# One kernel, one change: how a transposed layer norm reaches TensorE in the last tiles

### What does this kernel compute?

```python
# block 0
h = LN(x); p = h @ w_in + b_in                       # 96 -> 192
local = depthwise_conv3x3(p)
mixed = 0.25 * (ema_lr + ema_rl + ema_tb + ema_bt)(local) + local
x = x + LN(mixed) @ w_out + b_out
x = x + gelu(LN(x) @ w1 + b1) @ w2 + b2              # 96 -> 384 -> 96
# block 1
xn = LN(x); u = xn @ Wu + bu; g = sigmoid(xn @ Wg + bg)
h = 0
for _ in range(8): h = g * (h @ A) + (1 - g) * u
x = x + h
x = x + gelu(LN(x) @ mlp_w1 + mlp_b1) @ mlp_w2 + mlp_b2   # this LN is "LN4"
```

### What was edited?

Four things are changed. The store of a turned tile to DRAM is one DMA of whole rows where it was four, and the read back is three DMAs where it was one; the store of y comes behind these reads in SyncE's order. LN4 of tile 6 no longer goes through DRAM: TensorE transposes it in iteration 7 into bank 7, ScalarE makes the high part and a copy, and GpSimd the low part from that copy, both still in iteration 7. In iteration 8 TensorE's order is new: the first third of m1, the transposes of the last tile's h, the rest of m1, eight products of m2, the last tile's LN4 transposes, the last four products of m2. The last tile's LN4 is normalized as three quarters on ScalarE and one on VectorE, where it was two and two, and on ScalarE it now comes after the third gelu.

```diff
...
+def ln4_moved(t):
+    return 0 <= t < TILES - 2
+def ln4_beside(t):
+    return t == TILES - 2
...
         xt3, xt4 = sb("xt3", TILE), sb("xt4", TILE)
-        moved3, moved4 = (nc.dram_tensor(f"moved{k}", (D, TILE), F32, kind="Internal").ap() for k in (3, 4))
+        moved3, moved4 = (nc.dram_tensor(f"moved{k}", (P, CHUNKS * D), F32, kind="Internal").ap() for k in (3, 4))
         hid1 = sb("hid1", HJ * TILE)
...
             "gu_ready", "step_done", "hs_first", "q_ready", "hs_step", "h8_ready", "trh_done", "x4_ready",
-            "bn4_step", "var4_ready", "ln4_step", "xn4_ready", "x4b_ready", "tr4_done", "x4_split", "x4_lo",
+            "bn4_step", "var4_ready", "ln4_step", "xn4_ready", "x4b_ready", "tr4_done", "x4_copied", "x4_split", "x4_lo",
             "hid1_psum", "gelu1_done", "m2_done", "y_ready", "y_stored")}
...
                 sp.wait_ge(s[done], a + 1)
-                wait(sp, s[loaded], 16 * a)
-                to = moved.rearrange("(b j) (g n) -> g j b n", b=3, g=4)
-                for g in range(4):
-                    sp.dma_start(to[g], blocks[32 * g:32 * (g + 1), :].rearrange("j (b n) -> j b n", b=3))\
-                      .then_inc(s[stored], 16)
+                wait(sp, s[loaded], 48 * a)
+                sp.dma_start(moved, blocks[:, :]).then_inc(s[stored], 16)
...
-                sp.wait_ge(s[stored], 64 * (a + 1))
+                sp.wait_ge(s[stored], 16 * (a + 1))
                 wait(sp, s[free], count)
-                sp.dma_start(xt[0:D, :], moved).then_inc(s[loaded], 16)
+                for b in range(3):
+                    sp.dma_start(xt[32 * b:32 * (b + 1), :].rearrange("j (g n) -> j g n", g=4),
+                                 moved.rearrange("(g j) (b n) -> b j g n", g=4, b=3)[b]).then_inc(s[loaded], 16)
...
                     store_blocks(blocks3, moved3, "blocks3_done", "moved3_stored", "xt3_loaded", n - VIA_DRAM)
-                if tile_known(p):
-                    store_y(p)
-                if tile_known(m) and not is_last(m):
+                if ln4_moved(m):
                     store_blocks(blocks4, moved4, "blocks4_done", "moved4_stored", "xt4_loaded", m)
...
                     load_moved(xt3, moved3, "moved3_stored", "xt3_loaded", "x3_lo", n if n > VIA_DRAM else 0, n - VIA_DRAM)
-                if tile_known(m) and not is_last(m):
+                if ln4_moved(m):
                     load_moved(xt4, moved4, "moved4_stored", "xt4_loaded", "x4_lo", m, m)
+                if tile_known(p):
+                    store_y(p)
             store_y(TILES - 2)
...
                 f, c, m, u = i + 1, i, i - 1, i - 2
-                if tile_known(u) and not is_last(u):
+                if ln4_moved(u):
                     pool.wait_ge(s["x4_split"], u + 1)
...
                     add_row(x4b[m % 2][:, :], x4[:, :], rows[:, 2 * D:3 * D], s["x4b_ready"])
+                if ln4_beside(m):
+                    pool.wait_ge(s["x4_copied"], 1)
+                    pool.wait_ge(s["x4_split"], m + 1)
+                    pool.wait_ge(s["hid1_psum"], 3 * m)
+                    split_low(xl4, xt4, xh4).then_inc(s["x4_lo"], 1)
                 ln3_std(i + 3)
...
                     else:
-                        act.wait_ge(s["xt3_loaded"], 16 * (f - VIA_DRAM + 1))
+                        act.wait_ge(s["xt3_loaded"], 48 * (f - VIA_DRAM + 1))
                         act.activation(in_place(xh3), landed(xt3), ACT.Copy).then_inc(s["x3_split"], 1)
...
                     act.wait_ge(s["x4_ready"], x4_count(m))
-                    wait(act, s["blocks4_done"], m)
+                    wait(act, s["blocks4_done"], min(m, TILES - 2))
                     if is_last(m):
-                        scale_rows(xn4, x4, rs4, s["xn4_ready"], range(2))
+                        act.wait_ge(s["tr4_done"], 1)
+                        scale_rows(xn4, x4, rs4, s["xn4_ready"], range(3))
+                    elif ln4_beside(m):
+                        scale_rows(xn4, x4, rs4, s["xn4_ready"])
                     else:
...
             def split4(u):
-                if tile_known(u) and not is_last(u):
-                    act.wait_ge(s["xt4_loaded"], 16 * (u + 1))
+                if ln4_moved(u):
+                    act.wait_ge(s["xt4_loaded"], 48 * (u + 1))
                     wait(act, s["x4_lo"], u)
...
                 gelu(1)
-                normalize4(m)
+                if not is_last(m):
+                    normalize4(m)
                 gelu(2)
                 evac_gu(f)
+                if ln4_beside(m):
+                    act.wait_ge(s["tr4_done"], 1)
+                    act.wait_ge(s["x4_lo"], m)
+                    act.wait_ge(s["hid1_psum"], 3 * m)
+                    act.activation(xh4[0:D, :], bank[7][0:D, :], ACT.Copy).then_inc(s["x4_split"], 1)
+                    act.activation(xt4[0:D, :], bank[7][0:D, :], ACT.Copy).then_inc(s["x4_copied"], 1)
                 if is_last(m):
+                    normalize4(m)
                     wait(act, s["x4_lo"], m)
...
                     for h in range(2):
-                        act.wait_ge(s["tr4_done"], 1 + h)
+                        act.wait_ge(s["tr4_done"], 2 + h)
                         act.activation(xh4[0:D, half(h)], last_bank(h)[0:D, half(0)], ACT.Copy)\
...
                     dve.wait_ge(s["xn3_ready"], 4 * n + 4)
-                    wait(dve, s["moved3_stored"], 64 * (n - VIA_DRAM))
+                    wait(dve, s["moved3_stored"], 16 * (n - VIA_DRAM))
                     dve.transpose(blocks3[:, :], xn3[:, :]).then_inc(s["blocks3_done"], 1)
...
             def turn_blocks4(m):
-                if tile_known(m) and not is_last(m):
+                if ln4_moved(m):
                     dve.wait_ge(s["xn4_ready"], 4 * m + 4)
-                    wait(dve, s["moved4_stored"], 64 * m)
+                    wait(dve, s["moved4_stored"], 16 * m)
                     dve.transpose(blocks4[:, :], xn4[:, :]).then_inc(s["blocks4_done"], 1)
...
                 dve.wait_ge(s["ln4_step"], m + 1)
-                dve.wait_ge(s["blocks4_done"], m)
+                dve.wait_ge(s["tr4_done"], 1)
                 dve.wait_ge(s["x4_lo"], m)
-                for k in (2, 3):
+                for k in (3,):
                     dve.tensor_scalar(xn4[:, k * D:(k + 1) * D], x4[:, k * D:(k + 1) * D], rs4[:, k:k + 1], None,
...
                 pe.wait_ge(s["xn4_ready"], 4 * m + 4)
+                if ln4_beside(m):
+                    pe.wait_ge(s["gelu1_done"], 3 * (m - 1) + 1)
+                    transposes(bank[7], xn4, s["tr4_done"])
+                    return
                 pe.wait_ge(s["x4_ready"], x4_count(m))
...
                             pe.wait_ge(s["x4_split"], g + 1)
+                            if ln4_beside(g):
+                                pe.wait_ge(s["x4_copied"], 1)
                         w = slice(P * j, P * (j + 1))
...
                 m2(p, 10, 11)
+                if is_last(m):
+                    m1(0)
+                    h_transposes(m)
+                    m1(1)
+                    m1(2)
+                    m2(g, *range(8))
+                    ln4_transposes(m)
+                    m2(g, *range(8, 12))
+                    return
                 h_transposes(m)
...
                     gu(f, 1)
+                if ln4_beside(m):
+                    ln4_transposes(m)
                 for h in range(2):
...
                     m2(g, 6 + h)
-                if is_last(m):
-                    ln4_transposes(m)
-                    m2(g, 8, 9, 10, 11)
```

### What did one profiled run look like?

One profiled execution on the slowest core, in us unless ns is written; L12 is line 12 of the kernel. 1 busy time (PEld: TensorE's weight loads), 2 busy tenths in 40 slices (PEclk: granted clock), 3 DMA queues, 4 the chain that ended last, 5 costly groups with the idle time before them and its releaser, 6 DMA issues.

```text
span 236.9 us, 4147 instructions
## 1 busy us (share of the span) xinstructions
PE 224.4 (95%) x1328; PEld 184.7 (78%) x1328; DVE 184.3 (78%) x464; ACT 136.8 (58%) x307; POOL 149.0 (63%) x179
## 2 busy tenths in 40 slices
PE   8999788999999999999999999999899999998894
PEld 6696657798988888878886886888688776887694
DVE  7699999999999998972579877796778676677321
ACT  5667784969687757574724837364454625340421
POOL 6464796879898878597676627558492909272500
PEclk9999999999999999999999999999999999999679
DMA  3951000000000000000000140504233231212101
GB/s 106 242 155 33 1 0 0 4 0 3 0 1 0 4 0 0 3 0 0 3 0 1 23 114 8 125 1 103 66 94 74 68 102 33 66 36 66 33 17 51
DMA packets 12358, 9.70 MB, mean 41 GB/s; under 512 B 1489, under 2 KB 10929, under 8 KB 12337
## 3 DMA queue, kind: packets, MB, share of 16 engines
q1 hardware_dynamic: 12048, 9.36, 14.9%
q10 hardware_dynamic: 288, 0.09, 0.2%
HBM read 5.51 MB, written 3.93 MB: 40 GB/s over the span
## 4 chain that ended last, share of the span: by engine, by line
PE 46%; issue 22%; POOL 17%; DVE 12%; ACT 2%; POOLq 0%; DVEq 0%; ACTq 0%
PE bank L1507 7%; PE pM L1333 7%; POOL xl L550 6%; POOL hs L557 5%; DVE cA L1048 4%; POOL rs L417 3%; PE pM L1669 3%; DVE cB L1048 2%; PE bank L1550 2%; POOL x4b L428 2%; PE bank L1254 2%; PE bank L1382 2%; PE bank L1449 2%; PE bank L1555 2%; PE pA L1420 2%
## 5 line engine op out<-in xcount | busy, mean ns | idle before, releaser
L1048 DVE SCALAR_TENSOR_TENSOR cA<-pA,cols,cA 128x528 f32<-128x528 f32 x54 | 40.6, 753 | 0.2
L417 POOL TENSOR_TENSOR rs<-var,power 128x4 f32<-128x4 f32 x32 | 32.5, 1016 | 13.0 <-DVE var L939 12.5
L550 POOL TENSOR_TENSOR xl<-xt,xh 96x512 fp32r<-96x512 f32 x12 | 15.3, 1279 | 31.8 <-ACT xh L877 31.8
L1669 PEld LDWEIGHTS pM<-w,hid 128*128 128x128 f32 x192 | 31.5, 202 | 4.6
L1333 PEld LDWEIGHTS pM<-w,hid 128*128 128x128 f32 x192 | 28.4, 191 | 5.7 <-issue 1.0
L1669 PE MATMUL pM<-w,hid 128*128 128x96 f32 x192 | 30.4, 279 | 0.0
L1128 DVE SCALAR_TENSOR_TENSOR q<-th,bank 96x256 f32<-96x256 f32 x48 | 19.2, 412 | 12.9 <-PE bank L1382 12.8
L1333 PE MATMUL pM<-w,hid 128*128 128x96 f32 x192 | 28.9, 266 | 0.0
L1382 PE MATMUL pA<-q,a_half 96*96 96x256 f32 x96 | 27.0, 380 | 0.2 <-DVE q L1128 0.2
L1048 DVE SCALAR_TENSOR_TENSOR cB<-bank,cols,cB 128x256 f32<-128x256 f32 x56 | 26.3, 470 | 0.0
L1507 PE MATMUL bank<-local,mix 128*128 128x384 f32 x64 | 24.8, 497 | 0.1
(11 more groups left out here) (246 smaller groups left out, 605.1 us busy)
## 6 DMA issues: line engine op xcount, KB each, us to landing
moved<-blocks SPq DMA_DIRECT2D x48, 48.0 KB, 1.7
xt<-moved SPq DMA_DIRECT2D x12, 192.0 KB, 2.4
x_all<-in_x SPq DMA_DIRECT2D x8, 192.0 KB, 2.8
out<-y SPq DMA_DIRECT2D x7, 192.0 KB, 2.0
w<-in_w SPq DMA_DIRECT2D x1, 480.0 KB, 5.8
w<-in_w SPq DMA_DIRECT2D x1, 336.0 KB, 3.5
mix<-in_mix SPq DMA_DIRECT2D x1, 256.0 KB, 3.8
out<-y SPq DMA_DIRECT2D x2, 96.0 KB, 2.1
```

The lines of the kernel that those rows point to most:

```text
L417: pool.tensor_tensor(rs[:, :], var[:, :], power[:, :], ALU.pow).then_inc(step, 1)
L550: return pool.tensor_tensor(in_place(lo), landed(v), in_place(hi).bitcast(F32), ALU.subtract)
L1048: dve.scalar_tensor_tensor(out=acc, in0=src, scalar=col(f"k{'AB'[grp]}{k}"), in1=acc, op0=ALU.mult, op1=ALU.add).then_inc(s["conv_step"], 1)
L1669: last = pe.matmul(dst, hid1[:, j * TILE + k * P:j * TILE + (k + 1) * P], wc1("m2", j * D, (j + 1) * D), start=j == 0 and (k == 0 if whole ...
```

### What were the times without the change?

| | |
|---|---|
| runs (3), median | 239.33 us (237.86 to 239.82) |
| profiled execution | 238.78 us, its span 236.9 us |
| busy: PE, DVE, POOL, ACT | 224.4, 184.3, 149.0, 136.8 us |
| one write of turned blocks to DRAM, one read back: issue to landing (median) | 1.7 us, 2.4 us |
| low part of a tile on POOL (L550), high part on ACT (L877) | 1279 ns, 631 ns |
| reciprocal deviation of LN4 on POOL (L417) | 1016 ns |

### What did the forecast say?

TensorE was taken to set the end in iteration 8. Waits of 1.9 us and 3.2 us of clock, 5.1 less 1.1 for transposes and new waiting, gave about 4 us: 235.3 us, range 233.0 to 238.3.

### Did it help?

The kernel now needs 3.6% less time.

| kernel | median us (runs) | ratio to before, same chip (95% interval) |
|---|---|---|
| before | 239.53 (237.86 to 239.82, 4) | |
| changed | 230.37 (229.89 to 231.90, 4) | 0.9642 (0.9578 to 0.9707) |

The change takes 9.2 us off; 4.0 us were forecast. The profiled execution of the changed kernel took 230.03 us, its span is 228.2 us against 236.9 us. Lines of code have other numbers in it: the recurrence is L1407 (was L1382), m2 L1700 (was L1669), m1 L1676, L1677 and L1682 (were L1645, L1646 and L1651).

What follows compares the result with a forecast made beforehand.

Steps and rivals of the forecast that it cites:

- The step that failed: In the earlier tiles' DRAM path: one write saves three issues, three reads add two; counted as nothing, give or take 1 us.
- one sum of waits, 3.0 us for the low part: In the earlier tiles, three TensorE waits for the low part were said to sum to 3.0 us.
- Tile 6 on TensorE: Iterations 7 and 8: without tile 6's DRAM trip, waits and low clock go; 5.1 less 1.1, about 4 us gained.
- two waits of 1.9 us gone: Iteration 8: TensorE's waits for tile 6's high part (1.31 us) and low part (0.63 us) go, 1.9 us.
- half of 6.45 us of low clock back: Iteration 8: with no long gap ahead, TensorE's 6.45 us of work runs at full clock, giving back 3.2 us.
- 0.72 us for the transposes: A cost against the gain: four transposes, at most 0.72 us.
- The new waiting: A cost, estimated at about 0.4 us: waiting for the last tile's LN4, which starts behind a third of m1.
- The rival: Three reads land 0.6 us later, TensorE waits in six tiles (3.8 us), clock still falls; 242.2 us; slower by over 1%: 0.05.

### Why was the prediction wrong?

The prediction was 235.3 us, in a range of 233.0 to 238.3; 230.37 us were measured.

**The main cause of the outcome.** The larger part of the gain is the way through DRAM of the tiles that LN3 and LN4 turn. With that path alone, one write and three reads in place of four writes and one read and y's store behind them, the kernel took 232.38 us and the kernel before 237.96 beside it, a ratio of 0.9759. What makes it shorter is one write in place of four: with the write cut into four issues of the same rows, and all else of the path kept, the kernel took 243.41 us, the kernel before 236.99. The rest is tile 6 turned on TensorE: with the old DRAM path put back into the changed kernel it took 235.62 us, the kernel before 237.96, a ratio of 0.9852.

**The step that failed: "One write saves three issues, three reads add two, so I count this as nothing, give or take 1 us."** The term came to 4.0 us in the rounds of the two traces, and to 5.6 us between the medians with the path alone. The step counted issues and should have asked which of them stand in the chain from the turned tile to the high part on ScalarE. All four writes do: before, in iteration 4, they are issued one after the other from 175.28 us, the last at 176.70, and the read of LN4 starts at 178.42, when that one has landed. After, one write starts at 172.47 and the read at 174.35: 1.88 us in place of 3.14. Of the six reads the three of LN3 are issued while LN4's write is in flight, and only the last two of LN4 add to the chain, some 0.9 us; from the first of LN4's reads to the high part it is 2.92 us in place of 2.40.

A long issue of SyncE has a part in it that nobody foresaw. In iterations 3 and 5 before, one write of the chain took 1.76 us to issue instead of 0.43, and the trip, from the end of VectorE's block transpose to the start of the high part, took 7.16 and 7.29 us. Without the extra 1.33 us it would have been 5.8 and 6.0 (an estimate), and in the rounds of all eight traces no trip up to 6.13 us made TensorE wait, while each from 6.44 us on did. After, the long issue falls on a read of LN3. It still makes the trip longer there, 5.40 and 5.74 us against 4.80 to 5.14 in the other iterations, but there is room for it. So the new path does not remove the long issue; it leaves room for it.

The step also read one sum of waits, 3.0 us for the low part, and not the rounds. Every other round, from one of VectorE's sums of y to the next, was slow: with trips of 6.8 to 7.3 us TensorE stood idle for 0.6 to 0.9 us, for the low part and in two of three rounds for the high part too, and the rounds were 1.0 to 1.3 us longer; with trips of 5.5 to 5.8 us it did not wait. After, no trip is longer than 5.74 us, and three slow rounds, 4.0 us, are gone. The Trainium skill, in "DMA: Bandwidth & Descriptors" under "Rules for kernel authors", advises one transfer of 128 partitions rather than two of disjoint halves, as both use the same DMA engines. The runs agree with the advice, 232.38 us with one write of 128 rows and 243.41 with four of 32; what they show as the reason here is the issues one after the other.

**Tile 6 on TensorE: the mechanism was right, its size hangs on what else is there.** Foreseen were two waits of 1.9 us gone, half of 6.45 us of low clock back, 0.72 us for the transposes and 0.4 us of new waiting, about 4 us. In the pair of traces the time from the last sum of y in the rounds to the end became 4.7 us shorter: m1 waits for nothing, the clock is 1.00 throughout iteration 8, the transposes take 0.60 us. Put alone, with the old path, it brought 2.3 us between the medians (235.62 against 237.96) and 3.5 us by the ratio (2.4 to 4.6); on top of the new path 2.0 us between the medians (230.37 against 232.38, which did not run side by side). Two reasons are seen. With the shorter path alone the wait for tile 6 was already 0.69 us instead of 1.31. And the low stretch, taken from a single trace, is not the same in every run: the mean granted clock of a run was 0.986 or less in 14 of 19 runs of the kernel before (the trace with 6.45 us of low clock has 0.986) and 0.991 to 0.999 in the other five. With the new path and tile 6 through DRAM seven of eight runs had 0.992 or more. With tile 6 on TensorE and the old path six of eleven had 0.998 or more, the others 0.994 or less; the trace of one of these shows the clock falling in the rounds instead.

**What was right about the clock.** Before, TensorE was busy for 0.69 us of 2.00 and waited twice in m1; then the granted clock was 0.50 (1.2 GHz) until 227.3 us. With those gaps gone it stayed at 1.00 (2.4 GHz), and all four runs of the changed kernel had a mean of 0.996 or more. The Trainium skill, in "TensorE: Matmul & The Clock Gate" under "What's actually happening", has the engine at half clock by default and at full clock through activity; these traces agree, with 0.50 and 1.00.

**The new waiting was under-sized.** The estimate was 0.4 us; TensorE idled 0.80 us ahead of tile 6's m2. The profile names the second gelu. But m2 starts (217.41 us) 0.11 us after VectorE's sum of y ends (217.30), which frees m2's bank and for which the program lets m2 wait; that sum comes later because a third of m1 runs ahead of the transposes of h. With iteration 8 put back into the old order that sum ends at 216.78 and m2's loads start at 216.89; from the sum of y of tile 4 to the first half of the last y it takes 17.90 us, against 18.57 in the changed kernel. So the new order, with its split of the last normalization, shows no gain, and in these traces it costs 0.7 us; the median was 229.77 us with the old order and 230.37 us with the new one, not side by side.

**The rival.** The way to slower was that three reads land later, by two issues of 0.3 us, and TensorE waits for them. The two issues take 0.4 us each. With three reads behind four writes the kernel is slower (243.41 us; its layout in DRAM is the new one too); with three reads behind one write it is not.

### What carries over to other kernels?

Issues that follow one another on one queue are part of a round trip's latency: of a chain store, wait, load, count the issues that stand between the data's being ready and the last landing, and leave out those that run in the flight of another. Look at the length of each round, not at the sum of waits: one round in two that is 1.3 us longer shows a chain at the edge of its slack. Ahead of a stretch of TensorE work, a gap of a microsecond or two may cost more in the clock of that stretch than in itself (here 1.9 us of waits, and then 6.45 us at half clock), but the length of a low stretch read from one trace is not a constant: look at the mean granted clock of several runs.

### What did the runs show of the hardware that was not expected?

In each of the eight traces, one of SyncE's DMA issues in round 3 and one in round 5 took 0.9 to 2.1 us instead of 0.43, on whatever issue came there: a write, a read or y's store; with four writes in the new layout a read in round 1 took 2.09 us as well. The transfer in flight takes longer with it: in the changed kernel, from the issue of LN4's write to the read that waits for it, 2.40 and 2.66 us in iterations 3 and 5, 1.88 in iteration 4. The cause was not tested.

The low clock lasted differently in the traces of kernels that differ little: 6.8 us in iteration 8 before and with four writes in the new layout, 3.4 us with only y moved and with the new path. It differs between runs of one kernel as well: the mean granted clock of the kernel before was 0.971 to 0.999 in 19 runs, most often 0.986. With the old path and tile 6 on TensorE it fell in the rounds in the one trace, to 0.50 for 3.4 us from 146.6 us on, after 6.10 us in which TensorE was busy for 4.92, and once more from 201.2 us on.
